# FFN tail of a fused attention and FP4 FFN kernel: activations turned sooner, the last token tile's passes put together, identity turnings around its turning

## The chip, the cores and the metric

The kernel runs on the eight cores of one Trainium2 chip, one program, no exchange between cores. Each core has a tensor engine (TensorE, PE in the profile; its weight loads are PEld), a vector engine (VectorE, DVE), a scalar engine (ScalarE, ACT), a general engine (GpSimd, POOL) and a queue for transfers (SyncE, SP). Every engine works through its own list of instructions in the order in which it is written; semaphores join the lists. The metric is the device time in microseconds (us) of the slowest core.

## The reference, cut to what matters

Four sequences of 1024 tokens with 256 features go through a memory layer and an FFN, each with a residual and a layer norm behind it. In the FFN every linear layer rounds its input and its weights to FP4 in blocks of 16:

```python
def fp4_linear(x, w):
    xq = fp4_quant_dequant(x)          # scale = max|block| / 6, then the nearest of 8 magnitudes
    wq = fp4_quant_dequant(w)
    return jnp.einsum('bsk,nk->bsn', xq, wq)
...
gate = fp4_linear(x, w_gate)           # 256 -> 704
y = fp4_linear(x, w_up)
h = jax.nn.silu(gate) * y
return fp4_linear(h, w_down)           # 704 -> 256
...
x = _layernorm(x + attention(x), axis=-1)
x = _layernorm(x + ffn(x), axis=-1)
```

## The kernel before, in words

A core owns four tiles of 128 tokens of one sequence (0 to 3 below) and reads the four tiles ahead of them, from which it needs the state of the memory. Ahead of everything, the tokens come by DMA in three groups (the first tile, three tiles, five tiles), are scaled by their norm and turned into columns. ScalarE squares a group (L477), GpSimd takes the inverse root (L375), VectorE scales (L784), TensorE turns (L1246), ScalarE copies the columns out (L485). The key and value projections (L1286) run on a high and a low part of each number. For the first two tiles ScalarE makes the high part (L490) and VectorE subtracts to get the low one: `first_columns_low`, L811. The value weights are split on VectorE (`values_high`, L800) once their DMA has come.

The tail, from about 239 us on, is the FFN of the four tiles. For a tile j the hidden features are in two halves: s = 0 with 384 and s = 1 with 320 columns. The steps, by line of the profile:

- VectorE norms the tile and rounds it to FP4 in seven passes (L935 to L959; two of them, both L954 and L951, add and take off a magic number). ScalarE gives one operand, a square (`square_tokens`, L587). For the last tile the passes write `raw_gate`.
- TensorE turns the rounded tile (`turn`, L1365), ScalarE copies it out (L573). `hidden_half` (L1438) makes gate and up of one half: four matmul rows in the profile for each.
- ScalarE takes silu of the gate (L714) and copies up (L721); VectorE multiplies them (L1174) and rounds the product, in `yT`, by the same passes, for which ScalarE gives `square_hidden` (L592).
- TensorE turns the rounded hidden features, `down_transposes` (L1601), six rows for a tile; ScalarE copies them out, `h_transposed` (L729, and L732 for the last 64 rows); `down` (L1610) multiplies by the down weights, twelve rows for a tile.
- VectorE adds the residual (L1184) and does the layer norm; the rows go out by DMA.

Nothing plans this: the order on each engine is the order of the calls in the four blocks of code, and a generator for each half (`h00` to `h31`) gives out VectorE's passes one at a time, by `go` and `by_turns`. `keep_clock` (L1446) makes TensorE turn the identity matrix into a bank that nobody reads; so far only the start of the program calls it.

Of the kernel before, what the change touches and what calls it, by code (L numbers as in the profile page):

```python
# [14 lines left out]
P = 128  # L15
# [30 lines left out]
def titans_attention_then_fp4_ffn(nc, window, own, store_g, retrieve_g, w_kv, w_q, w_step, w_mom, w_decay, w_gate,  # L46
                                  w_combine, mh_gamma, mem_w0, mem_w1, ff_gate, ff_up, ff_down, out):
    ctx = ExitStack()
    with ctx:
# [142 lines left out]
        b_h1, b_pred, b_T, b_mix, b_x, b_vals = (bank[j] for j in range(6))  # L192
# [108 lines left out]
        def turned_before(key):  # L301
            return TURN_ORDER.index(key)

        def turn_bank(key):
            return {("end", OWN - 2): b_mix, ("end", OWN - 1): b_vals}.get(key, b_T)

        def turn_jobs(key):
            if key[0] == "end":
                return x_jobs(key[1])
            kind, j = TURNS[key]  # L310
            return fw_group(j) if kind == "w" else x_jobs(j)
# [153 lines left out]
        def _(act):  # L465
# [104 lines left out]
            def turn(key):  # L570
                act.wait_ge(turn_pe, turned_before(key) + 1)
                for s, (_, rows, cols, dst) in enumerate(turn_jobs(key)):
                    ins = nc.scalar.activation(dst, turn_bank(key)[0:cols, s * P:s * P + rows], ACT.Copy)  # L573
                ins.then_inc(turn_act, 1)
# [10 lines left out]
            def square_tokens(j):  # L585
                act.wait_ge(f_x, j * (LN_OPS + QOPS - 1) + LN_OPS + TO_BLOCKS)
                nc.scalar.activation(xm, xq[j % 2], ACT.Square, scale=MAGIC_ROOT).then_inc(f_xsq, 1)  # L587

            def square_hidden(j, s):
                c0, c1 = FF_HALVES[s]  # L590
                act.wait_ge(f_hc[j % 2][s], j // 2 * HOPS + TO_BLOCKS - 1)
                nc.scalar.activation(hm[j % HIDDENS][:, c0:c1], hx[j % HIDDENS][:, c0:c1], ACT.Square,  # L592
                                     scale=MAGIC_ROOT).then_inc(f_hsq[s], 1)
# [10 lines left out]
            def retrieve_vT(r):  # L604
                act.wait_ge(pe_vT, r + 1)
                nc.scalar.activation(vT[0][:, :], b_T[:, :], ACT.Copy).then_inc(act_vT, 1)
# [109 lines left out]
            def ups_out(j, s):  # L716
                act.wait_ge(f_gu[s], 2 * j + (1 if ups_first(j, s) else 2))
                if j >= 2:
                    act.wait_ge(f_h[s], j - 1)
                cols = FF_HALVES[s][1] - FF_HALVES[s][0]  # L720
                nc.scalar.activation(ups[j % 2][s][:, 0:cols], up_bank[s][:, 0:cols], ACT.Copy).then_inc(f_up[s], 1)  # L721

            def h_transposed(j, s):
                act.wait_ge(f_hTp[s], j + 1)
                if j >= 2:
                    act.wait_ge(f_down, j - 1)
                m0, m1 = HT_BLOCKS[s]
                whole = m1 - m0 - (1 if s else 0)
                ins = nc.scalar.activation(hT[j % 2][:, m0:m0 + whole, :],  # L729
                                           hT_bank[s][:, 0:whole * P].rearrange("p (m n) -> p m n", m=whole), ACT.Copy)  # L730
                if s:
                    ins = nc.scalar.activation(hT[j % 2][0:LASTM, MT - 1, :], hT_bank[s][0:LASTM, whole * P:(whole + 1) * P], ACT.Copy)  # L732
                ins.then_inc(f_hT[s], 1)
# [13 lines left out]
            ups_out(1, 0)  # L747
            ups_out(2, 1)
            retrieve_vT(RLAST)
            square_hidden(1, 1)  # L750
            silu_gate(2, 1)
            square_hidden(1, 0)
            silu_gate(2, 0)
            ups_out(2, 0)
            h_transposed(0, 0)
            square_tokens(OWN - 1)
            h_transposed(0, 1)
            turn(("end", OWN - 1))
            square_hidden(2, 1)
            silu_gate(3, 0)  # L760
            square_hidden(2, 0)
            ups_out(3, 0)
            silu_gate(3, 1)
            ups_out(3, 1)
            for s in range(2):
                h_transposed(1, s)
            square_hidden(3, 0)
            for s in range(2):
                h_transposed(2, s)
# [5 lines left out]
        def _(dve):  # L775
# [4 lines left out]
            def normalise(g, t0, t1):  # L780
                dve.wait_ge(rstd_done, g + 1)
                for t in range(t0, t1):
                    rows = tile_rows(t)
                    nc.vector.tensor_scalar(xw[0:rows, t, :], xw[0:rows, t, :], rstd[0:rows, t:t + 1], None, ALU.mult).then_inc(y_done, 1)  # L784
# [24 lines left out]
            def first_columns_low(t):  # L809
                dve.wait_ge(cur_high, t + 1)  # L810
                nc.vector.tensor_tensor(cur_v[t][1], bank[4 + t][:, 0:KD * P].rearrange("p (k n) -> p k n", k=KD),  # L811
                                        cur_v[t][0].bitcast(F32), ALU.subtract).then_inc(cur_low, 1)
# [47 lines left out]
            dve.wait_ge(k_in[1], 16)  # L860
            keys_low(0, 1)
            normalise(1, *XGROUPS[1])
            dve.wait_ge(sg_set, 1)
            dve.wait_ge(v_in[0], 16)
            values_high(0, 0)
            first_columns_low(1)
            values_high(0, 1)
            for k in range(KD):
                values_low(0, k)
# [96 lines left out]
            def by_turns(*works, steps=QOPS):  # L966
                for _ in range(steps):
                    for work in works:
                        next(work, None)
# [145 lines left out]
            for n in range(N0, STEPS):  # L1115
# [41 lines left out]
                if n + 1 in X_AT:  # L1157
                    tokens = ffn_tokens(X_AT[n + 1])
# [47 lines left out]
            tokens = ffn_tokens(OWN - 1)  # L1206
# [3 lines left out]
            go(h10, 1)  # L1210
            go(tokens, 5)
            by_turns(h11, h10, tokens, steps=1)
            by_turns(h11, tokens, h10, tokens, steps=1)
            by_turns(h11, h10, steps=1)
            go(h21, 1)
            by_turns(h20, h21, steps=3)
            go(results[0], 1)
# [17 lines left out]
        def _(pe):  # L1235
# [121 lines left out]
            def turn(key):  # L1357
                j = turned_before(key)
                kind, g = TURNS.get(key, ("x", key[1]))
                if kind == "w":  # L1360
                    pe.wait_ge(fw_q, QOPS * fw_pieces(g))
                else:
                    pe.wait_ge(f_xq, g + 1)
                for s, (src, rows, cols, _) in enumerate(turn_jobs(key)):
                    ins = tr(turn_bank(key)[0:cols, s * P:s * P + rows], src, ident[0:rows, 0:rows])  # L1365
                ins.then_inc(turn_pe, 1)
# [37 lines left out]
            def combine(r):  # L1404
                pe.wait_ge(act_vT, r + 1)
                for j, (x, y) in enumerate(SPLIT):
                    if x == 1:
                        pe.wait_ge(dve_vlow, r + 1)
                    for h in range(HPG):
                        ins = mm(b_vals[:, 0:D], vT[x][:, h * DH:(h + 1) * DH], wc_v[y][:, (r % HG) * HPG + h, :],  # L1410
                                 start=(h == 0 and j == 0), stop=(h == HPG - 1 and j == len(SPLIT) - 1))
                ins.then_inc(pe_comb, 1)
# [17 lines left out]
            def hidden_half(j, s, part):  # L1430

                pe.wait_ge(turn_act, X_TURNED[j])
                if j > 0:
                    pe.wait_ge((f_sig, f_up)[part][s], j)
                dst = (gate_bank, up_bank)[part][s]
                c0, c1 = FF_HALVES[s]
                for k in range(KD):
                    ins = mm(dst[:, 0:c1 - c0], xT[j][:, k, :], wgu[:, k, part * I_FF + c0:part * I_FF + c1],  # L1438
                             start=(k == 0), stop=(k == KD - 1))
                ins.then_inc(f_gu[s], 1)  # L1440


            def keep_clock(region, count):

                for _ in range(count):
                    tr(region, ident[:, :], ident[:, :])  # L1446
# [147 lines left out]
            def down_transposes(j, s):  # L1594
                pe.wait_ge(f_hq[s], j + 1)
                if j > 0:
                    pe.wait_ge(f_hT[s], j)
                for m in range(*HT_BLOCKS[s]):
                    rows = P if m < MT - 1 else LASTM
                    c0 = (m - HT_BLOCKS[s][0]) * P  # L1600
                    ins = tr(hT_bank[s][0:rows, c0:c0 + P], hx[j % HIDDENS][:, m * P:m * P + rows], ident[:, :])  # L1601
                ins.then_inc(f_hTp[s], 1)
# [29 lines left out]
            hidden_half(2, 1, 0)  # L1632
            pe.wait_ge(turn_act, len(TURNS) + 1)
            combine(RLAST)
            hidden_half(2, 0, 0)
            hidden_half(2, 0, 1)
            for s in range(2):
                down_transposes(0, s)
            for s in range(2):
                down(0, s)  # L1640
            pe.wait_ge(dve_res, RLAST + 1)
            turn(("end", OWN - 1))
            pe.wait_ge(turn_act, len(TURNS) + 2)
            for s in range(2):
                for part in range(2):
                    hidden_half(3, s, part)

            for j in range(1, OWN):
                for s in range(2):
                    down_transposes(j, s)  # L1650
                for s in range(2):
                    down(j, s)

# [47 lines left out]
```

## Time and profile before

| | us |
|---|---|
| median of 3 runs (lowest, highest) | 282.99 (282.35, 284.73) |
| profiled execution, its own time | 282.88 |
| its span on the slowest core, core 2 | 281.1 |
| spans of the eight cores | 279.1 to 281.1 |

Busy shares of core 2's span: TensorE 95%, its weight loads 84%, VectorE 81%, ScalarE 51%, GpSimd 28%. The span runs from a core's first to its last instruction, so the time of an execution is some 1.8 us more than the longest span. All times in rows are counted from the start of a core's span.

### The profile page before, as it was taken

Reading aid. Unit: us, or ns where it says so; the run is one execution under the profiler, and the core shown is the slowest. Engines: PE = TensorE matmul, PEld = TensorE weight load, DVE = VectorE, ACT = ScalarE, POOL = GpSimd, SP = SyncE. Lnnn points to the kernel's source line nnn. Section 1 sums busy time; section 2 is a strip of 40 time slices with the busy share of each in tenths; the row PEclk is TensorE's granted clock in tenths of the full one; section 3 lists DMA queues with packets and bytes.
Section 4 is the critical chain, followed back from the end, with each engine's and each line's share of the span. In section 5 each row is a group of like instructions: output and inputs, shape, how many; then the busy total and the mean of one; then the engine's idle time right before and its main releaser. Section 6 shows DMA issues by size and latency. Waiting matters only on the chain.

```text
span 281.1 us, 5579 instructions; the slowest of 8 cores (279.1 to 281.1 us)
## 1 busy us (share of the span) xinstructions
PE 268.0 (95%) x2090; PEld 237.2 (84%) x2090; DVE 226.7 (81%) x529; ACT 143.8 (51%) x354; POOL 79.1 (28%) x111
## 2 busy tenths in 40 slices
PE   7889999999999999999999999999999999997993
PEld 7679899899999998879899999889999986775662
DVE  0458988778787895698979989897967889999984
ACT  3667578976856742645361543536344343524440
POOL 4421120110120001062617426172353535420112
PEclk9999999999999999999999999999999999999998
DMA  6999502000000000000000000000000000000002
GB/s 105 215 300 273 198 3 75 2 0 2 0 2 1 2 2 0 2 0 2 0 2 1 2 0 2 2 0 1 3 0 2 0 2 0 2 1 0 0 2 75
DMA packets 8250, 9.04 MB, mean 32 GB/s; under 512 B 1888, under 2 KB 6688, under 8 KB 8224
## 3 DMA queue, kind: packets, MB, share of 16 engines
q1 hardware_dynamic: 8224, 8.69, 11.5%
q8 instruction: 17, 0.28, 0.4%
q14 instruction: 9, 0.07, 0.1%
HBM read 8.17 MB, written 0.52 MB: 31 GB/s over the span
## 4 chain that ended last, share of the span: by engine, by line
PE 68%; DVE 17%; issue 5%; ACT 3%; DMA 3%; SPq 2%; POOL 1%; POOLq 0%; DVEq 0%; ACTq 0%
PE bank L1286 14%; PE bank L1352 10%; PE bank L1319 7%; PE bank L1325 5%; PE bank L1331 4%; PE bank L1373 4%; PE bank L1302 4%; PE bank L1385 4%; DVE U L1016 4%; PE bank L1422 4%; DMA W<-L_attn_w_kv 3%; PE bank L1410 3%; PE bank L1396 3%; DVE mom L1000 2%; PE bank L1438 2%
## 5 line engine op out<-in xcount | busy, mean ns | idle before, releaser
L415 POOL TENSOR_TENSOR W<-U,w 128x512 f32<-128x512 f32 x32 | 41.2, 1288 | 33.7 <-DVE U L1016 33.7
L1016 DVE SCALAR_TENSOR_TENSOR U<-U,gates,mom 128x256 f32<-128x256 f32 x64 | 32.7, 551 | 0.0
L1286 PE MATMUL bank<-wkv_high,cur_high 128*128 128x512 f32 x64 | 28.1, 439 | 2.2 <-DVE cur_low L811 1.1
L1000 DVE SCALAR_TENSOR_TENSOR mom<-mom,gates,bank 128x256 f32<-128x256 f32 x64 | 27.6, 471 | 0.4 <-PE bank L1422 0.4
L389 POOL CAST cur_high<-yT 128x256 fp32r<-128x256 f32 x10 | 4.8, 476 | 78.2 <-PE bank L1286 53.5
L1286 PE MATMUL bank<-wkv_low,cur_high 128*128 128x512 f32 x64 | 25.3, 395 | 0.0
L1286 PE MATMUL bank<-wkv_high,cur_low 128*128 128x512 f32 x64 | 25.2, 394 | 0.0
L1438 PE MATMUL bank<-wgu,raw_gate 128*128 128x320 f32 (+1 forms) x64 | 20.7, 464 | 0.6 <-ACT raw_gate L573 0.6
L397 POOL TENSOR_TENSOR vrs<-vss,neghalf 128x4 f32<-128x4 f32 x8 | 8.7, 1086 | 40.9 <-DVE vss L891 40.9
L558 ACT ACTIVATE W<-kk,token_weight 128x128 f32<-128x128 f32 x64 | 20.1, 388 | 0.0
L1331 PE MATMUL bank<-w1T,turned 128*128 128x128 f32 x128 | 17.9, 283 | 0.0
L1325 PE MATMUL bank<-w,turned 128*128 128x128 f32 x128 | 17.5, 280 | 0.0
L578 ACT ACTIVATE qT<-bank 128x512 f32<-128x512 f32 x8 | 4.8, 598 | 24.1 <-PE bank L1373 24.1
L1325 PEld LDWEIGHTS bank<-w,turned 128*128 128x128 f32 x128 | 15.9, 191 | 1.3 <-ACT turned L616 0.6
L1302 PE MATMUL bank<-w,turned_k 128*128 128x128 f32 x128 | 16.9, 275 | 0.0
L1041 DVE SCALAR_TENSOR_TENSOR dh<-dsl,bank 128x512 f32<-128x512 f32 x12 | 8.2, 686 | 10.8 <-PE bank L1331 10.8
L1385 PE MATMUL bank<-qT,W 128*128 128x64 f32 x128 | 16.3, 270 | 0.3 <-DVE mom L1000 0.3
L1385 PEld LDWEIGHTS bank<-qT,W 128*128 128x128 f32 x128 | 15.7, 192 | 1.1 <-DVE mom L1000 0.8
L1438 PEld LDWEIGHTS bank<-wgu,raw_gate 128*128 128x128 f32 x64 | 11.5, 190 | 6.0 <-ACT raw_gate L573 0.8
L1373 PE MATMUL bank<-yT,wq 128*128 128x128 f32 x128 | 16.3, 280 | 0.0
L1286 PEld LDWEIGHTS bank<-wkv_high,cur_high 128*128 128x128 f32 x64 | 12.1, 189 | 4.6 <-DVE cur_low L811 2.0
L668 ACT ACTIVATE turned<-bank 128x512 f32<-128x512 f32 x8 | 4.8, 598 | 21.8 <-PE bank L1319 21.8
(189 smaller groups left out, 682.8 us busy)
## 6 DMA issues: line engine op xcount, KB each, us to landing
W<-L_attn_w_kv SPq DMA_DIRECT2D x2, 512.0 KB, 8.0
mom<-L_attn_w_combine SPq DMA_DIRECT2D x1, 1024.0 KB, 14.9
wq<-L_attn_w_q SPq DMA_DIRECT2D x1, 1024.0 KB, 16.5
raw_down<-L_ffn_w_down SPq DMA_DIRECT2D x1, 704.0 KB, 13.2
raw_gate<-L_ffn_w_gate SPq DMA_DIRECT2D x1, 640.0 KB, 8.1
raw_up<-L_ffn_w_up SPq DMA_DIRECT2D x1, 640.0 KB, 8.4
W<-L_attn_w_kv SPq DMA_DIRECT2D x2, 256.0 KB, 6.0
wgu<-window SPq DMA_DIRECT2D x1, 512.0 KB, 6.2
```

The lines of the kernel that those rows point to most:

```text
L415: nc.gpsimd.tensor_tensor(W_v[:, h:h + 2, c, :], u, w01[:, None, :].broadcast_to([P, 2, 2 * DH]), ALU.add).then_inc(pool_W, 1)
L558: ins = nc.scalar.activation(kk_w[n % 3][:, s, hs], kk[n % 2][:, hs], ACT.Copy, scale=tw_v[:, i, s, hg * HPG + h:hg * HPG + h + 1])
L1000: nc.vector.scalar_tensor_tensor(out=mom_v[:, h, :], in0=mom_v[:, h, :], scalar=gates_v[:, h, chunk:chunk + 1], in1=dW_bank[pair][c][:, e ...
L1016: nc.vector.scalar_tensor_tensor(out=u_new, in0=u_old, scalar=gates_v[:, H + h, chunk:chunk + 1], in1=mom_v[:, h, :], op0=ALU.mult, op1=AL ...
L1286: ins = mm(dst[:, :], cur_v[load % 2][x][:, k, :], w[y][:, k, c0:c0 + GW], start=(k == 0 and j == 0), stop=(stop and k == KD - 1 and j == ...
L1302: ins = mm(b_h1[:, hs], turned_k[:, hs], w01[:, 0:DH], start=True, stop=True)
L1325: ins = mm(b_pred[:, hs], turned[:, hs], w01[:, DH:2 * DH], start=False, stop=(h == HPG - 1))
L1331: ins = mm(b_mix[:, hs], turned[:, hs], w1T[:, :], start=True, stop=True)
L1352: ins = mm(sum_bank[s][pair][:, (2 * e + layer) * DH:(2 * e + layer + 1) * DH], left[:, s, hs], right[:, hs], start=(i == 0 and layer == 0 ...
L1373: ins = mm(b_mix[:, h * DH:(h + 1) * DH], wq_v[:, k, c0:c0 + DH], yT_v[:, k, col:col + P], start=(k == 0), stop=(k == KD - 1))
L1385: ins = mm(b_x[:, q], W_v[:, hg * HPG + h, c, 0:DH], qT[hg][:, q], start=True, stop=True)
L1438: ins = mm(dst[:, 0:c1 - c0], xT[j][:, k, :], wgu[:, k, part * I_FF + c0:part * I_FF + c1], start=(k == 0), stop=(k == KD - 1))
```

## The change

It does five things. VectorE takes the low part of the second tile's columns before it waits for the value weights. ScalarE copies out the turned hidden features of tiles 0 and 1 earlier in its list, and TensorE turns them earlier. VectorE does the last four passes of the last token tile one behind the other, no longer between passes of tile 1. TensorE turns the identity six times before it turns the last token tile, and five times after. The halves of tile 3 on TensorE are parted, and tile 1's turning stands between them.

```diff
@@ ScalarE
             retrieve_vT(RLAST)
+            for s in range(2):
+                h_transposed(0, s)
             square_hidden(1, 1)
             silu_gate(2, 1)
             square_hidden(1, 0)
             silu_gate(2, 0)
             ups_out(2, 0)
-            h_transposed(0, 0)
             square_tokens(OWN - 1)
-            h_transposed(0, 1)
             turn(("end", OWN - 1))
+            for s in range(2):
+                h_transposed(1, s)
             square_hidden(2, 1)
             silu_gate(3, 0)
             square_hidden(2, 0)
             ups_out(3, 0)
             silu_gate(3, 1)
             ups_out(3, 1)
-            for s in range(2):
-                h_transposed(1, s)
             square_hidden(3, 0)
@@ VectorE
             normalise(1, *XGROUPS[1])
+            first_columns_low(1)
             dve.wait_ge(sg_set, 1)
             dve.wait_ge(v_in[0], 16)
             values_high(0, 0)
-            first_columns_low(1)
             values_high(0, 1)
@@ VectorE
             by_turns(h11, h10, tokens, steps=1)
-            by_turns(h11, tokens, h10, tokens, steps=1)
-            by_turns(h11, h10, steps=1)
+            go(tokens)
+            by_turns(h11, h10, steps=2)
@@ TensorE
             combine(RLAST)
+            for s in range(2):
+                down_transposes(0, s)
             hidden_half(2, 0, 0)
             hidden_half(2, 0, 1)
             for s in range(2):
-                down_transposes(0, s)
-            for s in range(2):
                 down(0, s)
             pe.wait_ge(dve_res, RLAST + 1)
+            keep_clock(b_vals[:, 0:P], 6)
             turn(("end", OWN - 1))
+            keep_clock(b_T[:, 0:P], 5)
             pe.wait_ge(turn_act, len(TURNS) + 2)
+            for part in range(2):
+                hidden_half(3, 0, part)
             for s in range(2):
-                for part in range(2):
-                    hidden_half(3, s, part)
+                down_transposes(1, s)
+            for part in range(2):
+                hidden_half(3, 1, part)
 
             for j in range(1, OWN):
-                for s in range(2):
-                    down_transposes(j, s)
+                if j > 1:
+                    for s in range(2):
+                        down_transposes(j, s)
                 for s in range(2):
                     down(j, s)
```

TensorE's list in the tail, from the end of the memory layer's last product (L1410) to tile 1's down product, stood so before. Each pair of L1601 rows is the turning of one tile's hidden features; a count of 4 at L1438 is gate and up of one half.

```order
L1410 MATMUL bank<-wc_high,vT_low 128x256 x4
L1438 MATMUL bank<-wgu,raw_gate 128x384 x4
L1601 MATMUL bank<-ident,yT 128x128 x5
L1601 MATMUL bank<-ident,yT 64x128
L1610 MATMUL bank<-wd,raw_up 128x256 x6
L1365 MATMUL bank<-ident,raw_gate 128x128 x2
L1438 MATMUL bank<-wgu,raw_gate 128x384 x4
L1438 MATMUL bank<-wgu,raw_gate 128x320 x4
L1601 MATMUL bank<-ident,yT 128x128 x5
L1601 MATMUL bank<-ident,yT 64x128
L1610 MATMUL bank<-wd,raw_up 128x256 x6
```

The same stretch of TensorE's list with the change:

```order
L1410 MATMUL bank<-wc_high,vT_low 128x256 x4
L1601 MATMUL bank<-ident,yT 128x128 x5
L1601 MATMUL bank<-ident,yT 64x128
L1438 MATMUL bank<-wgu,raw_gate 128x384 x4
L1610 MATMUL bank<-wd,raw_up 128x256 x6
L1446 MATMUL bank<-ident 128x128 x6
L1365 MATMUL bank<-ident,raw_gate 128x128 x2
L1446 MATMUL bank<-ident 128x128 x5
L1438 MATMUL bank<-wgu,raw_gate 128x384 x4
L1601 MATMUL bank<-ident,yT 128x128 x5
L1601 MATMUL bank<-ident,yT 64x128
L1438 MATMUL bank<-wgu,raw_gate 128x320 x4
```

Tile 0's turning went ahead of tile 2's first half, tile 1's turning between tile 3's halves, and eleven identity turnings came around the turning of the last token tile.

ScalarE's list around its copy of the last token tile (L573), as a piece of the difference; L729 and L732 taken away here are tile 0's, those added are tile 1's, and L592 behind them is the square of tile 2's second half:

```order
-L729 ACTIVATE raw_up<-bank 128x384
-L587 ACTIVATE qm<-raw_gate 128x256
-L729 ACTIVATE raw_up<-bank 128x256
-L732 ACTIVATE raw_up<-bank 64x128
-L573 ACTIVATE raw_gate<-bank 128x128 x2
+L587 ACTIVATE qm<-raw_gate 128x256
+L573 ACTIVATE raw_gate<-bank 128x128 x2
+L729 ACTIVATE raw_up<-bank 128x384
+L729 ACTIVATE raw_up<-bank 128x256
+L732 ACTIVATE raw_up<-bank 64x128
 L592 ACTIVATE mom<-yT 128x320
```

The square of tile 2's second half now stands behind three copies that wait for tile 1's turning.

VectorE's list where the last token tile's passes (on `raw_gate`) lay between tile 1's passes (on `yT`):

```order
 L951 SCALAR_TENSOR_TENSOR yT<-raw_down,yT 128x384
 L951 SCALAR_TENSOR_TENSOR raw_gate<-qm,raw_gate 128x256
+L954 SCALAR_TENSOR_TENSOR raw_gate<-qm,raw_gate 128x256
+L959 TENSOR_TENSOR raw_gate<-raw_gate,x_scale 128x256
 L954 SCALAR_TENSOR_TENSOR yT<-raw_down,yT 128x320
-L954 SCALAR_TENSOR_TENSOR raw_gate<-qm,raw_gate 128x256
 L954 SCALAR_TENSOR_TENSOR yT<-raw_down,yT 128x384
-L959 TENSOR_TENSOR raw_gate<-raw_gate,x_scale 128x256
 L959 TENSOR_TENSOR yT<-yT,h_scale 128x320
```

The token tile's last two passes moved ahead of two passes of tile 1, and each now directly follows the pass whose result it reads.

## Rows read from the trace of the kernel before

**Rows 1.** The list of cores: span, mean granted TensorE clock.
```profile
core 1: 280.9 us, clock 0.994
core 2: 281.1 us, clock 0.997
```
**Rows 2.** The chain that ended last, core 2: start us, us, what.
```profile
262.49 0.52 ACT mom L592
263.04 0.56 DVE yT L951
```
**Rows 3.** Timeline of core 2's tail, TensorE: start, us, engine, line [idle before <-releaser].
```profile
250.50 2.74 PE L1438 MATMUL bank<-wgu,raw_gate 128*128 128x384 f32 x8
253.08 0.82 PE L1601 MATMUL bank<-ident,yT 128*128 128x128 f32 x6
255.08 3.05 PE L1610 MATMUL bank<-wd,raw_up 128*128 128x256 f32 x12 [1.18 <-ACT raw_up L729]
258.06 0.44 PE L1365 MATMUL bank<-ident,raw_gate 128*128 128x128 f32 x2
259.09 4.97 PE L1438 MATMUL bank<-wgu,raw_gate 128*128 128x384 f32 x16 [0.58 <-ACT raw_gate L573]
...
269.17 3.02 PE L1610 MATMUL bank<-wd,raw_up 128*128 128x256 f32 x12 [0.34 <-ACT raw_up L729]
```
**Rows 4.** Timeline of core 2's start, by engine.
```profile
15.21 0.50 PE L1286 MATMUL bank<-wkv_high,cur_high 128*128 128x512 f32 x1 [1.06 <-DVE cur_low L811]
...
12.83 0.38 ACT L490 ACTIVATE cur_high<-bank 128x256 fp32r<-128x256 f32 x1
...
17.12 0.40 ACT L477 ACTIVATE wd<-wgu 128x257 f32<-128x257 f32 x1
...
20.52 2.09 DVE L784 TENSOR_SCALAR wgu<-wgu,rstd 128x256 f32<-128x256 f32 x5 [0.53 <-POOL rstd L375]
```
**Rows 5.** The last window transfer of core 2: its issue, and its time to landing.
```profile
L337 SPq DMA_DIRECT2D wgu<-window x1: 533/533/533, 8.8 to 8.8; - x1
...
DMA to landing us min/median/max: 8.1/8.1/8.1
```
**Rows 6.** Timeline of core 1, ScalarE: the first square of the last token group.
```profile
17.04 0.42 ACT L477 ACTIVATE wd<-wgu 128x257 f32<-128x257 f32 x1 [0.91 <-DMA wgu<-window]
```
**Rows 7.** Timeline of core 2's tail, VectorE.
```profile
253.69 0.42 DVE L935 TENSOR_REDUCE x_max<-x 128x16 f32<-128x256 f32 x1
254.15 0.17 DVE L938 TENSOR_SCALAR x_inv<-x_max 128x16 f32<-128x16 f32 x1
...
255.93 0.42 DVE L951 SCALAR_TENSOR_TENSOR raw_gate<-qm,raw_gate 128x256 f32<-128x256 f32 x1
256.27 0.48 DVE L954 SCALAR_TENSOR_TENSOR yT<-raw_down,yT 128x320 f32<-128x320 f32 x1
...
262.25 0.49 DVE L951 SCALAR_TENSOR_TENSOR yT<-mom,yT 128x320 f32<-128x320 f32 x1
```
**Rows 8.** Timeline of core 2, TensorE: identity turnings at the program's start.
```profile
1.51 4.92 PE L1446 MATMUL bank<-ident 128*128 128x128 f32 x22 [1.51 <-POOL ident L361]
...
10.74 0.82 PE L1446 MATMUL bank<-ident 128*128 128x128 f32 x6
...
12.08 0.49 PE L1446 MATMUL bank<-ident 128*128 128x128 f32 x3
```
**Rows 9.** Timeline of core 2's tail, ScalarE.
```profile
258.54 0.45 ACT L573 ACTIVATE raw_gate<-bank 128x128 f32<-128x128 f32 x2 [2.52 <-PE bank L1365]
261.75 0.47 ACT L592 ACTIVATE mom<-yT 128x320 f32<-128x320 f32 x1 [2.76 <-DVE yT L947]
...
264.43 0.76 ACT L729 ACTIVATE raw_up<-bank 128x384 f32<-128x384 f32 x2
265.07 0.27 ACT L732 ACTIVATE raw_up<-bank 64x128 f32<-64x128 f32 x1
```
**Rows 10.** The page: granted TensorE clock in 40 slices of the span, in tenths.
```profile
PEclk9999999999999999999999999999999999999998
```

## The prediction

> **What bounds it now.** I read the list of cores first: cores 1 and 2 are the slow ones, 0.2 us apart [rows 1], so a gain has to come on both. Then the chain of waits, in order of time. In the tail it runs over ScalarE's squares and VectorE's passes, not over TensorE: the square of tile 2 at 262.49 releases VectorE's L951 at 263.04 [rows 2]. TensorE has time to spare there: it waits 1.18 us for ScalarE's copies of tile 0 and 0.58 us for the turned last token tile [rows 3]. So in the tail a wait that TensorE loses is worth nothing by itself; what counts is when VectorE gets its operands. At the program's start it is the other way about: TensorE waits 1.06 us for L811 [rows 4], and the reader should ask what the next thing is that has to arrive there.
>
> **The low columns sooner.** Their operand is there at 12.83 + 0.38 = 13.21, so L811 can run at about 13.2 instead of behind the value weights, and TensorE's 1.06 us of waiting goes [rows 4]. What is late next is the last token group. Its squares on ScalarE began at 17.12, and VectorE's scaling of it at 20.52, behind GpSimd [rows 4]; TensorE cannot turn those tiles, nor VectorE go on, before that. ScalarE will be ready for the squares over 1 us sooner, but the group's last transfer was issued at 8.8 and took 8.1, so it lands at 16.9 [rows 5]. On core 2 the squares, and all behind them, can move by 17.12 - 16.9 = 0.2 us. On core 1 ScalarE waited 0.91 us for that transfer already [rows 6]: it gains nothing. No part of the transfer moves, since nothing in SyncE's list changed and the transfers ahead of it wait for none of this. Bounds: 0 (core 1) and 1.06 (the whole wait, if the data comes sooner in the measured runs). I take 0.2 on core 2 and 0 on core 1.
>
> **The token passes one behind the other.** A pass that reads the result of the one just ahead starts after its end: L938 at 254.15 against 253.69 + 0.42 = 254.11. One that doesn't starts before it: L954 at 256.27 against 255.93 + 0.42 = 256.35 [rows 7]. The difference is 0.12, and two pairs become dependent: VectorE is 0.24 later from there on. The token tile itself is done sooner, at 255.93 + 0.42 + 0.04 + 0.42 + 0.04 + 0.42 = 257.27.
>
> **Tile 0's copies, and the identity turnings ahead.** Six turnings take 0.82 and three 0.49, so one more costs 0.11 [rows 8]. TensorE turns tile 0 from 250.50 to 251.16; ScalarE is idle then and copies it. Tile 2's first half takes 253.08 - 250.50 = 2.58, to 253.74; the down product starts there, without its 1.18 us wait, and takes 258.06 - 255.08 = 2.98, to 256.72 [rows 3]. Six identity turnings, 0.66, to 257.38. So the turning of the last token tile starts at 257.38, not at 258.06: 0.68 sooner, though 0.1 later than the token tile allows, which is what the six identities cost. The next step was 258.54 - 258.06 = 0.48 later on ScalarE [rows 9] and 259.09 - 258.06 = 1.03 later on TensorE [rows 3]: 257.86 and 258.41. The five identities behind it end at 257.38 + 0.22 + 0.55 = 258.15 and lie inside that wait: nothing. Should the wait be gone they would cost 0.55. The upper bound for one is 4.92 / 22 = 0.22, as at the start of the program [rows 8]; the six would then take 1.34 and cost a further 0.7.
>
> What can identities give? The granted clock is at its full level, 2.4 GHz, through all slices of the tail [rows 10], across the waits of 1.18 and 0.58 too. So there is nothing to bring back, and I count no gain. The Trainium skill, TensorE: Matmul & The Clock Gate, Part 1, says that the throttled clock is the default, that activity releases it and that an idle engine falls back to half. If the wait for the last token tile had done that, the 4.97 us of L1438 behind it would shrink by half and the sum would be 2.5 us lower; the trace shows it did not happen, so by the row it is 0.
>
> **Tile 1's copies ahead of tile 2's square.** This is the term that decides. Tile 3's first half takes the 2.58 us that tile 2's took: 258.41 + 2.58 = 260.99. Then three turnings and the hand-over to ScalarE, 0.48 as for two plus 0.11: ScalarE's first L729 starts at 261.58. The three copies lasted from 264.43 to 265.07 + 0.27 = 265.34, that is 0.91, and ScalarE's rows overlap by 0.1, so the next instruction can start 0.81 later, at 262.39. That is the square of tile 2's second half, which ran at 261.75 [rows 9], the moment its operand was there. Queued behind it are tile 3's silu, the other square, and the rest of ScalarE's list; waiting for it is VectorE's L951, which at 262.25 had no slack: 261.75 + 0.47 + 0.03 = 262.25 [rows 7, 9]. So the pass moves to 262.89: +0.64. The 0.24 of the token passes lies inside this and is not added. From there to the end VectorE's passes follow each other by dependence, and the last tile's turning, down product and norm wait for them, so I let +0.64 through to the end. What TensorE won (0.68 at the turning, and tile 1's down product with its copies ready) only lengthens its next wait, before tile 2's down product: that needs ScalarE's copies of tile 2, which stand behind a square of tile 3 that is 0.64 late. Bounds of this term: 0, if the copies get through before the square's operand comes (TensorE 0.64 sooner than I put it; a gain is excluded, since no VectorE pass ahead of it gets shorter), and 0.64 + 0.7 = 1.3 with slow identities.
>
> **The sum.** Core 2: -0.2 + 0.64 = +0.44, 281.1 to 281.5. Core 1: +0.64, 280.9 to 281.5 [rows 1]. The slowest core is at 281.5, 0.45 above now. The profiled execution took 282.88, 0.11 under the median of 282.99. It would take 282.88 + 0.45 = 283.3; against the median, 283.4. I forecast **283.4 us**, which is no change: 1%, about what a measurement of this kernel can tell from none, is 2.8 us.
>
> **Rivals.**
>
> *The tail loses nothing.* ScalarE's copies of tile 1 fit ahead of the square. For it: the square's operand itself comes 0.24 later, and 0.4 us of earlier turning would do. Against it: the path up to the copies has no spare part, since it is made of TensorE and ScalarE rows that follow each other. Left is +0.24 from the token passes and -0.2: 282.88 + 0.0 = 282.9.
>
> *Both gains come through.* The last window transfer lands earlier in most runs than in the profiled one, the 1.06 us survive, and the tail is even or gains the 263.04 - 262.25 - 0.49 = 0.3 us for which VectorE waits between its two L951 [rows 2, 7]: 282.88 - 1.06 - 0.3 = 281.5. For it: landings are not the same on the cores (on core 1 ScalarE waited, on core 2 it did not). Against it: the slowest core counts, and it is likely to be one where the data came late. It is within 1% too.
>
> *The clock falls in the new wait: slower.* TensorE finishes tile 1's down product and tile 2's turning at about 258.41 + 2.58 + 0.66 + 2.2 + 2.98 + 0.66 = 267.5 (2.2 for the second half, 4.97 less 2.58 and the last row's tail), and then waits for tile 2's copies until 269.17 at the earliest, the time of that down product now, since ScalarE's list is late there and not early: 1.7 us or more, longer than any wait that [rows 3] show. If the granted clock went to 1.2 GHz in it, that down product of 3.02 us [rows 3] and the last tile's, which is its like, would take twice as long: +6, so 283.4 + 6 = 289.4. It decides from any fall before about 269; against it is that the 1.18 us wait left the clock whole [rows 3, 10]. The rule of the Trainium skill (TensorE: Matmul & The Clock Gate, Part 1) that an idle engine falls back speaks for it. No run here shows a wait this long in the tail.
>
> **How the numbers follow.** The forecast's mechanism 0.66; no loss in the tail 0.14; both gains 0.13; the clock 0.03; a longer queue on ScalarE than I see, still under 1%, 0.04. Low end: 282.88 - 1.06 = 281.8, the first gain whole and the tail even. High end: the forecast with slow identities, 283.4 + 0.7 = 284.1, and the three runs lie up to 1.7 above their median, of which I add 0.7: 284.8. For more than 1% faster (under 280.2) no case is there but an unseen one: 0.02. More than 1% slower (over 285.8) is the clock and a little: 0.05. Within 1%: 0.93.
>
> **What would show it.** In the changed kernel's timelines: L811 at 13.2 and L1286 at 14.1 without its wait, then L477 at 16.9, on some core with an idle time put down to the window, and L784 at 20.3; a gain there of near 1 us would prove the first term wrong. In the tail, times 0.2 less than those above: L1610 of tile 0 at 253.5 with no wait, six L1446 in 0.82, the turning at 257.2, L729 of tile 1 directly ahead of L592, and VectorE's L951 behind it with an idle time of about 0.4 put down to ScalarE's square. If that idle time is missing, the deciding step is wrong. If a slice of the granted clock ahead of the last falls, the clock rival holds. TensorE's waits before the last two down products should be longer than before; if they are shorter, VectorE was not what the tail waited for.

## The result, and the profile after

The changed kernel took **284.55 us** in the median of 20 runs (283.56 to 287.32), against 283.16 of the kernel before in runs beside it: a ratio of 1.0052, 95% interval [1.0032, 1.0071]. That is within 1%, as forecast, but 1.1 us over the forecast of 283.4, and surely not nothing. In some runs, of the kernel before and of versions tried below, a core, several, or a whole die showed a lower granted clock over long stretches: the ratios leave out the runs that it made much longer, the counts of cores those with a whole die, and in a profile that it touches the other cores are read.

The profiled execution took 284.6 us. Its list of cores (span, mean granted TensorE clock), beside [rows 1]:

```profile
core 1: 280.7 us, clock 0.988
core 2: 280.8 us, clock 0.989
core 3: 282.7 us, clock 0.994
...
core 5: 279.6 us, clock 0.999
...
core 7: 281.6 us, clock 0.994
```

The lowest mean clock of a core before was 0.994; cores 1 and 2 lie under it. The mean of a whole span can hide a short fall: core 3 has 0.994 and one all the same. The page's row of the granted clock on core 3, the slowest, beside [rows 10]:

```profile
PEclk9999999999999999999999999999999999999979
```

The last slice but one has dropped. The grouped view of the stretch from 267.4 to 273 us says by how much. Its columns are the stretch, its length, the busy times of the engines, then the mean granted clock; first core 3, then core 5:

```profile
267.40:273.00 5.60, 3.90 (x10) 2.97 (x10) 5.21 (x16) 1.79 (x5) 0.49 (x2) 0.70 0.01 3
...
267.40:273.00 5.60, 4.98 (x24) 3.75 (x25) 4.90 (x17) 1.74 (x6) 0.81 (x1) 1.00 0.02 3
```

A mean of 0.70 over 5.60 us is the lower level of 1.2 GHz for 2 x 0.30 x 5.60 = 3.4 us and 2.4 GHz for the rest. Cores 1, 2 and 7 show the same 0.70 in this stretch; cores 0, 4, 5 and 6 show 1.00. In the kernel before every core had 1.00 from 255 to 275 us.

Now TensorE's timeline on core 3 (start, us, operation, idle time before and its releaser), beside [rows 3]:

```profile
253.44 2.95 PE L1610 MATMUL bank<-wd,raw_up 128*128 128x256 f32 x12
256.32 0.87 PE L1446 MATMUL bank<-ident 128*128 128x128 f32 x6
257.03 0.42 PE L1365 MATMUL bank<-ident,raw_gate 128*128 128x128 f32 x2
257.29 0.71 PE L1446 MATMUL bank<-ident 128*128 128x128 f32 x5
258.04 2.82 PE L1438 MATMUL bank<-wgu,raw_gate 128*128 128x384 f32 x8
...
266.38 0.87 PE L1601 MATMUL bank<-ident,yT 128*128 128x128 f32 x6
269.10 4.71 PE L1610 MATMUL bank<-wd,raw_up 128*128 128x256 f32 x12 [1.85 <-ACT raw_up L729]
273.74 0.88 PE L1601 MATMUL bank<-ident,yT 128*128 128x128 f32 x6
274.96 3.02 PE L1610 MATMUL bank<-wd,raw_up 128*128 128x256 f32 x12 [0.34 <-DVE x L1184]
```

And the same product on core 5, where the clock stayed up:

```profile
267.36 3.02 PE L1610 MATMUL bank<-wd,raw_up 128*128 128x256 f32 x12 [1.84 <-ACT raw_up L729]
```

The two waits of 1.18 and 0.58 us are gone, and one of 1.85 us stands ahead of tile 2's down product, on all cores. On four of them that product then takes 4.64 to 4.71 instead of 3.02 us; the last tile's product is at full speed again. The fall itself comes at the end of the wait or behind it: by slices of 0.25 us from 0.1 us ahead of the product's start (core 7) to 0.75 us after it (core 2). The end of VectorE's list on core 3 waits for it:

```profile
262.52 0.49 DVE L951 SCALAR_TENSOR_TENSOR yT<-mom,yT 128x320 f32<-128x320 f32 x1 [0.40 <-ACT mom L592]
...
278.02 0.42 DVE L1184 TENSOR_TENSOR x<-bank,x 128x256 f32<-128x256 f32 x1 [1.93 <-PE bank L1610]
```

The first of these rows is the pass that the forecast rested on: in the kernel before it did not wait [rows 7], and now it waits 0.40 us for ScalarE's square.

A measure of the tail that leaves out the start of the program: from the norm statistics of the last token tile (VectorE's L916) to the end of VectorE's last instruction. On core 5 of the changed kernel that is

```profile
249.25 0.43 DVE L916 BATCH_NORM_STATS2 bst<-x 128x6 f32<-128x256 f32 x1
...
277.00 0.41 DVE L925 TENSOR_SCALAR x<-x,ymv,yrs 128x256 f32<-128x256 f32 x1 [0.66 <-POOL yrs L408]
```

277.00 + 0.41 - 249.25 = 28.16. By the same two lines the tail was 27.66 in the kernel before, to 0.01 on all cores. In the changed kernel it is 28.16 to 28.18 on the four cores without a fall of the clock, and 29.52 to 29.60 on the four with one. So in the tail the change costs **+0.5 us** on every core, and a fall costs **+1.4 us** more. All tails below are this measure.

### The profile page after: what moved, and what is told of

Read it like the earlier page. It is cut to its first block, busy times and chain, and to the rows that moved or that the text cites. A ratio compares the mean times of both kernels' runs of the same rounds, so it can differ in the third digit from the quotient of the medians.

```text
span 282.7 us, 5600 instructions; the slowest of 8 cores (279.6 to 282.7 us)
## 1 busy us (share of the span) xinstructions
PE 270.5 (96%) x2101; PEld 239.6 (85%) x2101; DVE 227.0 (80%) x529; ACT 144.0 (51%) x354; POOL 78.8 (28%) x111
## 4 chain that ended last, share of the span: by engine, by line
PE 70%; DVE 13%; issue 7%; ACT 4%; POOL 2%; DMA 2%; SPq 0%; POOLq 0%; DVEq 0%; ACTq 0%
PE bank L1286 13%; PE bank L1352 10%; PE bank L1319 7%; PE bank L1331 4%; PE bank L1325 4%; PE bank L1438 4%; PE bank L1373 4%; PE bank L1302 4%; PE bank L1385 4%; DVE U L1016 4%; PE bank L1422 4%; PE bank L1410 3%; PE bank L1396 3%; DVE mom L1000 2%; DMA W<-L_attn_w_kv 2%
## 5 line engine op out<-in xcount | busy, mean ns | idle before, releaser
L1286 PE MATMUL bank<-wkv_high,cur_high 128*128 128x512 f32 x64 | 28.1, 439 | 1.1 <-DVE wkv_low L796 0.5
L1286 PE MATMUL bank<-wkv_low,cur_high 128*128 128x512 f32 x64 | 25.3, 395 | 0.0
L1286 PE MATMUL bank<-wkv_high,cur_low 128*128 128x512 f32 x64 | 25.2, 394 | 0.0
L1438 PE MATMUL bank<-wgu,raw_gate 128*128 128x320 f32 (+1 forms) x64 | 20.9, 464 | 0.0
L1041 DVE SCALAR_TENSOR_TENSOR dh<-dsl,bank 128x512 f32<-128x512 f32 x12 | 8.2, 686 | 10.7 <-PE bank L1331 10.6
L1438 PEld LDWEIGHTS bank<-wgu,raw_gate 128*128 128x128 f32 x64 | 11.4, 190 | 5.2 <-ACT raw_gate L573 0.2
L1610 PE MATMUL bank<-wd,raw_up 128*128 128x256 f32 (+1 forms) x48 | 13.6, 432 | 2.2 <-ACT raw_up L729 1.9
```

The source lines that it names most:

```text
L1286: ins = mm(dst[:, :], cur_v[load % 2][x][:, k, :], w[y][:, k, c0:c0 + GW], start=(k == 0 and j == 0), stop=(stop and k == KD - 1 and j == ...
```

## The experiments

**Theory T:** ScalarE's longer queue ahead of tile 2's square costs 0.5 us, and through the wait of 1.85 us the clock falls on some cores, which costs the rest. **Rivals:** the falls have nothing to do with that wait; the identity turnings are the cost, or the cure; the place of ScalarE's copies is not what costs.

### Filling the wait

```
 for j in range(1, OWN):
     ...
+    if j == 2:
+        pe.wait_ge(f_up[0], OWN)
+        keep_clock(unused, 14)
     for s in range(2):
         down(j, s)
```

> The changed kernel with 14 more identity turnings on TensorE in its new wait of 1.85 us ahead of tile 2's down product. Nothing else differs, and they are meant to end before ScalarE's raw_up copy that this product waits for. Theory T (ScalarE's longer queue costs about 0.5 us on every core, and this wait lets the clock fall on about half of the cores, for about 1.4 us more there): no core shows half clock after 255 us, the tail from the last token's BN statistics (L916) to the last VectorE instruction is about 28.2 us on every core as on the undisturbed cores of the changed kernel, and the time is about 283.4 (ratio to before 1.000 to 1.003). Rival R1 (the falls have nothing to do with that wait): half clock in the tail on about 4 of 8 cores as in the changed kernel, tails of 29.5 there, time about 284.5 (ratio 1.005). Rival R2 (what TensorE does there costs time by itself): tails above 28.3 without a fall.

It took 283.67 us against 283.46 of before: 1.001 [0.9994, 1.0026]. TensorE's timeline on its slowest core, core 1, where the wait is now filled:

```profile
267.59 1.69 PE L1446 MATMUL bank<-ident 128*128 128x128 f32 x14
269.60 3.02 PE L1610 MATMUL bank<-wd,raw_up 128*128 128x256 f32 x12 [0.32 <-ACT raw_up L729]
```

The product starts when it did, since ScalarE's copy sets that, and runs at full speed. No core's clock fell before 276 us, and all eight tails are 28.15 to 28.17 us. Over all runs the list of mean clocks says the same: in the changed kernel 33 of 160 (20 runs of 8 cores) lie under 0.990, here none of 96, in the runs of before beside it 2 of 272. That count misses falls such as those of cores 3 and 7 above, whose means were 0.994. Theory T stands, and the rival that the falls are unrelated to this wait is out. Of the 1.4 us lost, the two ratios put about 1.2 down to the clock; the 0.5 us that every tail keeps would leave it about 0.9, and the intervals allow either.

### Without the identity turnings

```
-    keep_clock(b_vals[:, 0:P], 6)
     turn(("end", OWN - 1))
-    keep_clock(b_T[:, 0:P], 5)
```

> The changed kernel without its 11 identity turnings around the last token's turning. Theory T: they are neither the cost nor the cure; the wait ahead of tile 2's down product is as long as in the changed kernel (about 1.85 us) and the clock falls in it on about as many cores or more; undisturbed tails 28.0 to 28.2 us, time 284.3 to 284.8 (ratio about 1.005). Rival R2 (the identities cost what is lost): time about 283.0, tails back to 27.7. Rival R3 (the identities keep the clock up in this change): half clock already in the last token's turning or hidden products at 256 to 264 us, on several cores, and a time above 285.

284.87 us, 1.0044 [1.0023, 1.0065]: no better than the changed kernel, so they are not the cost. Tails without a fall were 28.22 to 28.24. But the clock fell in two places. On core 0 it was at the wait ahead of tile 2's down product, as in the changed kernel; on cores 2 and 6 it was already behind the last token's turning. TensorE on core 2, then on core 5, which had the same waits and no fall:

```profile
257.51 0.41 PE L1365 MATMUL bank<-ident,raw_gate 128*128 128x128 f32 x2 [0.71 <-DVE raw_gate L959]
258.50 4.51 PE L1438 MATMUL bank<-wgu,raw_gate 128*128 128x384 f32 x8 [0.58 <-ACT raw_gate L573]
...
256.80 0.41 PE L1365 MATMUL bank<-ident,raw_gate 128*128 128x128 f32 x2 [0.73 <-DVE raw_gate L959]
257.79 2.82 PE L1438 MATMUL bank<-wgu,raw_gate 128*128 128x384 f32 x8 [0.58 <-ACT raw_gate L573]
```

4.51 us against 2.82 for the same eight products, and a tail of 29.9. So the identities seem to do something in this change: they cover the place where they stand, which the early turnings left with more idle time. In the six profiled kernels that have them no clock fell there on any of 48 cores, against two of eight here, each in one execution. The rival that they are the cure holds in that part, and theory T for the rest, but for its tails, which it put at 28.0 to 28.2.

### ScalarE's copies put back

```
 turn(("end", OWN - 1))
-for s in range(2):
-    h_transposed(1, s)
 square_hidden(2, 1)
 silu_gate(3, 0)
 square_hidden(2, 0)
 ups_out(3, 0)
 silu_gate(3, 1)
 ups_out(3, 1)
+for s in range(2):
+    h_transposed(1, s)
```

> The changed kernel with ScalarE's copies of tile 1's turned activations put back behind the last silu of tile 3, as before the change; the early turnings of TensorE stay. Theory T: VectorE no longer waits for tile 2's square about 0.64 later, so the wait ahead of tile 2's down product is shorter, about 1.2 to 1.4 us, and the undisturbed tail is 27.7 to 27.8 us; time about 282.7 to 283.2 if that wait no longer lets the clock fall, 284 if it still does on some cores. Rival R1 (the copies' place is not what costs the 0.5): undisturbed tails stay at 28.2.

282.98 us, 0.9976 [0.9955, 0.9997]. On core 7, the slowest, TensorE's two late down products, and VectorE's pass:

```profile
264.51 3.05 PE L1610 MATMUL bank<-wd,raw_up 128*128 128x256 f32 x12 [0.91 <-ACT raw_up L729]
267.49 0.87 PE L1601 MATMUL bank<-ident,yT 128*128 128x128 f32 x6
268.71 3.02 PE L1610 MATMUL bank<-wd,raw_up 128*128 128x256 f32 x12 [0.34 <-ACT raw_up L729]
...
262.13 0.49 DVE L951 SCALAR_TENSOR_TENSOR yT<-mom,yT 128x320 f32<-128x320 f32 x1
```

L951 has no idle time again, and the tail is 27.83 to 27.85. The expectation missed how the waiting splits: 0.91 ahead of tile 1's product and 0.34 ahead of tile 2's, not 1.2 to 1.4 in one piece. No clock fell. One move of two lines on ScalarE thus cost 0.33 us directly and was the cause of the long wait. The other part of the 0.5 can be read too. Counted from the start of L916 on the same core, L951 begins after 10.95 us in the kernel before (core 2), 11.20 here (262.13 less 250.93) and 11.53 in the changed kernel (core 3). Here VectorE has no idle time in between, so those 0.25 us are its own passes: the 0.24 that the forecast put on the two pairs of dependent ones. This version beats the changed kernel. Its tail is 0.17 longer than before's, so a gain on the kernel before would have to lie ahead of the tail; the interval nearly reaches 1, and no run here shows where such a gain comes from.

### The token passes woven in again

```
-go(tokens)
-by_turns(h11, h10, steps=2)
+by_turns(h11, tokens, h10, tokens, steps=1)
+by_turns(h11, h10, steps=1)
```

> The changed kernel with the last token's passes of VectorE woven between those of tile 1's hidden layer again, as before the change. Theory T (with tile 0's turnings of TensorE and ScalarE's copies where the change puts them, the last token's residual is what TensorE's turning waits for, so the passes ahead are worth something by themselves): the wait ahead of the last token's turning grows by about 0.5 us, undisturbed tails are about 28.7 us instead of 28.2, and the time is 284.6 to 285.5 (ratio 1.005 to 1.009). Rival R6 (the passes ahead cost 0.24 us, as tile 1's hidden passes come that much later): undisturbed tails 27.9 to 28.0, time about 284.2. Rival R7 (their place changes nothing): tails 28.2.

285.44 us, 1.0072 [1.0049, 1.0095]. Tails without a fall were 28.79 to 28.80, and three cores had a fall at tile 2's wait. On core 5 the turning of the last token waits, in spite of the identities, and the loss reaches VectorE's pass:

```profile
258.27 0.44 PE L1365 MATMUL bank<-ident,raw_gate 128*128 128x128 f32 x2 [0.46 <-DVE raw_gate L959]
...
263.77 0.49 DVE L951 SCALAR_TENSOR_TENSOR yT<-mom,yT 128x320 f32<-128x320 f32 x1 [1.27 <-ACT mom L592]
```

The passes ahead are worth 0.6 us in the changed kernel, about what theory T had: they make the token tile ready just when TensorE comes to it.

### The early columns, alone and taken out

The first run is the kernel before with `first_columns_low(1)` ahead of the values' waits; the second is the changed kernel with that line put back.

> The kernel before with the low first columns moved ahead of the values' waits on VectorE, and nothing else of the change. Theory T (the first columns come about 0.3 us sooner, and what that gives ends at the landing of the last window): the first gate product's start comes 0.7 us sooner on TensorE, the down gradient (L1041) starts no sooner than about 10.7 us after the last window lands, so 0 to 0.8 us are gained by core, and on the slowest core 0 to 0.3: time about 282.9 (ratio 0.998 to 1.000), tails 27.7 as before. Rival R4 (the gain is carried to the end on every core): ratio 0.997 or less. Rival R5 (values that come later hold another engine back): ratio above 1.001.

> The changed kernel with the low first columns back behind the first of the values' high parts on VectorE. Theory T: the tail is the changed kernel's (28.2 us undisturbed, 29.5 where the clock falls ahead of tile 2's down product, on some 2 of 8 cores a run), the start is that of before; time 284.6 to 285.2 (ratio 1.005 to 1.007), so the early columns were worth 0 to 0.3 us in the changed kernel. Rival T2 (the early columns harm): time below 284.3.

Alone: 283.33 us, 1.0000 [0.9979, 1.0022]. Taken out of the changed kernel: 285.20 us, 1.0046 [1.0022, 1.0070], where the changed kernel had 1.0052. In both directions nothing that can be measured. The slowest core of the first, core 3: ScalarE's first square of the last token group waits for the landing, as on core 1 before [rows 6], and all else follows it.

```profile
14.48 0.48 PE L1286 MATMUL bank<-wkv_high,cur_high 128*128 128x512 f32 x1
...
17.41 0.42 ACT L477 ACTIVATE wd<-wgu 128x257 f32<-128x257 f32 x1 [0.90 <-DMA wgu<-window]
```

TensorE's wait of 1.06 us ahead of L1286 [rows 4] is gone, and the down gradient (L1041) starts 10.7 us after that square, as in this kernel, the one before and the changed one on every core where the square waits for the last window. Taken out, three of eight cores had the fall at tile 2's wait, with tails of 29.55 to 29.60, and the other five tails are 28.16 to 28.18: the early columns have no part in the tail.

### Splitting the last tile's turnings

A try at a better version: the last tile's two turnings go between down products.

```
 down(j, 0)
 if j == OWN - 2:
     down_transposes(OWN - 1, 0)
 down(j, 1)
 ...
down(OWN - 1, 0, (0,))
down_transposes(OWN - 1, 1)
down(OWN - 1, 0, (1, 2))
down(OWN - 1, 1)
```

It ran with the early columns, with the changed kernel less ScalarE's move, alone, and with the early columns once more.

> The kernel before with two edits: the low first columns moved ahead, and in the last tile the turnings of its hidden halves put between the down products (its first half between tile 2's two halves, its second half after the first block of its own product), so that the last turning's copy is ready when the down product reaches it; the order on ScalarE and VectorE, and everything around the last token, is as before. Theory T: the wait of 0.34 and the two gaps around it go, the tail is 27.1 to 27.3 us instead of 27.7, no wait is longer than before, so the clock stays at its upper level, and the time is 282.4 to 282.9 (ratio 0.996 to 0.998). Rival R8 (the last tile's product is bound by VectorE's hidden passes, not by TensorE's order): tail 27.7, ratio 1.000. Rival R9 (the blocks' order costs as much in waits as it saves): tail above 27.7.

> The changed kernel with tile 1's copies put back behind the last silu of tile 3 on ScalarE, and the last tile's turnings split as in the run beside this one. Theory T: what is left of the change (early turnings on TensorE, tokens ahead, identities) is worth nothing in the tail, so this ends 0.2 to 0.4 us later than the kernel before with the early columns and the split: tail 27.4 to 27.6 us, no fall of the clock, time 282.6 to 283.1 (ratio 0.997 to 0.999). Rival R10 (with ScalarE's queue mended the rest of the change gains): tail below 27.2, ratio below the other's.

> The kernel before with the last tile's turnings split between the down products, and nothing else: the first columns as before. Theory S (in the earlier run of both edits the tail was 0.46 us shorter on every core but the time was not, since with the early columns TensorE reached its first prediction (L1325) ahead of the landing, waited there up to 2 us, and the clock fell on some cores): tails 27.2 us, the start as before, spans 0.4 to 0.5 us shorter on every core, time 282.7 to 283.0 (ratio 0.997 to 0.999), and as few cores with a mean clock under 0.993 as in the runs of before. Rival S2 (a shorter tail is lost for another reason): ratio 1.000 or more with tails of 27.2.

> The kernel before with the early first columns and the split, again, on the chip of the run beside it. Theory S: more cores with a mean clock under 0.993 than with the split alone (about one core-run in ten against one in fifty), wherever the wait ahead of TensorE's first prediction is over 1 us; median about that of the kernel before, ratio 0.999 to 1.001. Rival S2 (the early columns are harmless, and the start was bad luck): as few such cores as with the split alone, ratio 0.996 to 0.998, lower than the split alone by 0.1 to 0.3 us.

| version | us | ratio to before | tail, no fall |
|---|---|---|---|
| early columns and split | 283.86 | 1.0006 [0.9978, 1.0033] | 27.21 |
| ScalarE's move undone, and split | 285.13 | 1.0045 [1.0022, 1.0068] | 27.46 |
| split alone | 283.07 | 0.9976 [0.9958, 0.9994] | 27.21 |
| early columns and split, again | 283.67 | 0.9996 [0.9970, 1.0021] | 27.21 |

The split takes 0.45 us off the tail of the kernel before, and 0.38 off the tail with ScalarE's move undone (27.84), as expected. The times expected from that came only with the split alone. VectorE's L1184 on core 2, first in the kernel before, where it waits for the last product, then with the split alone, where it doesn't:

```profile
276.40 0.42 DVE L1184 TENSOR_TENSOR x<-bank,x 128x256 f32<-128x256 f32 x1 [0.58 <-PE bank L1610]
...
275.54 0.43 DVE L1184 TENSOR_TENSOR x<-bank,x 128x256 f32<-128x256 f32 x1
```

The split alone is the best version tried beside the one with ScalarE's move undone, each 0.24% under before; but the two together were slower than before, so neither gain is safe. With the early columns the time does not follow the tail. Core 7 of the second version, the slowest at 284.3, shows one way in which that happens. TensorE at the program's start, and the grouped view of the stretch from 20 to 32 us (length, TensorE's busy time, granted clock):

```profile
20.27 1.16 PE L1325 MATMUL bank<-w,turned 128*128 128x128 f32 x8 [1.02 <-ACT turned L616]
...
22.37 1.08 PE L1246 MATMUL bank<-ident,wgu 128*128 128x128 f32 x4 [0.20 <-DVE wgu L784]
...
20.00:32.00 12.00, 11.20 (x67) 0.72 0.98 309
```

With its columns early, TensorE gets ahead of the landing, waits 1.02 us, and from 22.5 us on runs at half clock for 2 x 0.28 x 12.00 = 6.7 us: four turnings take 1.08 us, where they took 0.70 on core 2 of the first version. Yet that core had waited longer, and kept its clock:

```profile
20.37 1.16 PE L1325 MATMUL bank<-w,turned 128*128 128x128 f32 x8 [1.61 <-ACT turned L616]
```

With the token passes woven in again, core 7 waited 2.00 us at this place and was then at half clock to 43 us. How often this happens could not be settled. Of the first two versions 15 of 136 mean clocks lie under 0.993, of the early columns alone 3 of 96, of before 9 of 424. The repeat was to decide between the early columns and bad luck. Its profile had no fall at the start, only four tails at a clock of 0.81; the split alone had two such tails, and some cores of before, in the runs beside it, may have had them too (mean clocks of 0.984 to 0.987). That the early columns cost something there is argued, not shown.

## Why the prediction was right, and where it was not

- *The low columns sooner.* Borne out as far as the runs can tell: nothing on cores whose last window lands late, and the slowest core of the changed kernel is such a one (its square waits 0.44 us for the window). The 0.2 us taken on core 2 is too small to be seen in the times.
- *Token passes, identities, early turnings.* Right in size. From the statistics at 250.99 on core 3 (251.30 on core 2 before, so 0.31 to take off), the forecast's turning at 257.38, hidden product at 258.41 and L729 at 261.58 become 257.07, 258.10 and 261.27. The rows say 257.03, 258.04 and 261.22.
- *Tile 1's copies ahead of tile 2's square, "the term that decides".* The mechanism was right, the size a little high: 0.64 in the sum, 0.51 measured in the tails. L951 itself came 262.52 + 0.31 - 262.25 = 0.58 later, and 0.07 of that is lost on the way to the end. Without the move the tail is 0.33 shorter, as L951 no longer waits; the other 0.25 are the dependent passes, which the sum put at 0.24 and rightly let lie inside this term.
- *TensorE's next wait is only lengthened.* **This is the step that failed.** The sum counted that wait at nothing, since the slot was idle anyway. The wait's length was seen (1.7 or more; it was 1.85), and the rival was named with its place, but given a chance of 0.03 and a price of 6. It came about on four of eight profiled cores; in each of the 20 runs some core's mean clock was under 0.990, and in 13 of them that of the slowest; and it cost 1.4 on such a core, as the fall lasted 3.4 us and not to the end. The reason against it, that a wait of 1.18 us had left the clock whole, did not carry to 1.85: filling the wait brought 283.67. The rule of the Trainium skill (TensorE: Matmul & The Clock Gate, Part 1) that an idle engine falls back to half fits the rows of cores 1, 2, 3 and 7; the other four kept their clock after the same wait.
- *What can identities give?* Counted as no gain, by the granted clock of before. That was the wrong trace to read it from: the change itself made new idle time around the turning, and without the identities two of eight cores fell there, at +1.7 us on each. They were not slow either: six took 0.87 us, and not the 1.34 of the upper bound.

So the time was within the range, but with luck: the range reached up to 284.8 for slow identities and for scatter, and what filled it was neither. Of the 1.1 us over the forecast 0.2 are the kernel before, 283.16 in these runs and 282.99 in the three that the forecast started from; the other 0.9 fit the falls of the clock, the rival of least weight.

## What to carry to other kernels

Ask of an idle slot not only what it delays but what the engine's clock does in it: the gap ahead of one product grew from 0.34 to 1.85 us [rows 3], and the fall of the clock behind it cost a core 1.4 us where the reordering itself cost 0.5. When ScalarE's list is reordered, count for each move what stands behind it with no slack; here one tile's copies, moved ahead of one square, cost 0.33 us and opened the wait behind which the clock fell. The order of the token passes was worth 0.6 us with the other moves in place; by itself it was not tried. Filling a wait with identity turnings is cheap where the engine would wait anyway; look for the place in the profile after an edit, which can make a wait that the old profile did not have.

## What the runs showed of the hardware

Behind the same wait, 1.84 to 1.85 us at the same place, the clock fell on cores 1, 2, 3 and 7 and not on 0, 4, 5 and 6; behind two shorter ones of 0.71 to 0.73 and 0.58 us, it fell on two of eight cores. At the program's start one core kept its clock after a wait of 1.61 us and another lost it after one of 1.02. In each fall at these two places of the tail the lower level lasted 3.4 us, and full speed came back with TensorE at work. The length of the wait alone thus does not say whether a core falls; what does is not shown here.
